# Eight experts of a sparse feed-forward layer: from tiles of 128 rows with a float32 first layer to chunks of 320 rows with split operands in both layers

## The chip, the cores and the metric

One core of one Trainium2 chip runs the whole program. The metric is device time in microseconds (us), the median of three executions: 958.7 us before, with 956.77 and 960.28 as the lowest and the highest.

## The reference

The input is an image of 32 x 32 positions with 384 channels, 1024 tokens. Three blocks follow one another, each added to its input:

```python
x = x + _L0_conv_ref(_gn(x), ...)        # 12 heads, with relative positions
t = t + _L1_attn_ref(_ln_t(t), ...)      # 12 heads
t = t + _L1_ffn_ref(_ln_t(t), ...)       # 8 experts, each token goes to 2
```

The third is what the change is about:

```python
topv, topi = jax.lax.top_k(probs, 2)     # per token, of 8 experts
for e in range(8):
    h = relu(xr @ w1[e].T + b1[e])       # 384 -> 1536
    y = h @ w2[e].T + b2[e]              # 1536 -> 384
    out = out + tok_w[:, e:e+1] * y
```

All of it is float32. The reference computes every expert for every token and weights most of the results with zero; the kernel computes only the 2048 rows (token, expert) that count. Worked out with the reference on its own inputs, the experts get 229, 203, 278, 238, 285, 200, 305 and 310 rows.

## The kernel before, in words

The program is written by engine: each engine has its own instruction stream, and semaphores order them. TensorE (PE) multiplies, VectorE (DVE), ScalarE (ACT) and GpSimd (POOL) work elementwise, SyncE (SP) issues most transfers; ACT and POOL issue some.

The two attention blocks are left as they are by the change, but for writes of zeros on SP's queue. Behind the second, each of eight token tiles is projected (L779), added to the stream `t` (L1005), normalized on DVE (L1007 to L1012, result `tn`), turned by PE (L796) and multiplied with the gate (L802). DVE then ranks the experts of each token and computes a row number for each (token, expert) pair, `where_i` (L1017 to L1064). POOL scatters `tn` to DRAM by these numbers, 16 indirect transfers (L592), so that the rows of one expert lie together in `xs_dram`. While that goes on PE runs 47 multiplications whose results nobody reads (`busy`, L822).

The experts then run. Each expert starts at a multiple of 128 rows, so it takes the rows' number rounded up to tiles of 128. For a tile, PE turns the rows (`turn`, L838, three transposes), ACT copies them out of the bank (`xT`, L1200), and PE computes the first layer in float32 (L857): 12 hidden chunks times 3 input chunks, 36 matrix multiplications of 128 moving columns, each of which the profile lists as two. ACT adds the bias and the ReLU (L1220), DVE rounds the result to the reduced format float32r (`h_hi`, L1082, a cast) and takes the remainder (`h_lo`, L1084). The second layer (L868) is computed in float32r with three products in place of one, high with high, high with the weight's low part, low with high: 36 multiplications of 384 moving columns. DVE adds the bias (`ysb`, L1088), and ACT stores the result twice, to `ys_dram` and `low_dram` (L1192, L1193); in the last expert only once (L1196).

SP loads the weights of expert e+1 as soon as expert e's first tile is done, `w2` in three pieces (L332), then `w1` in three (L327), 768 KB each. POOL splits `w2` of every expert but the first into a high part (L602, 12 casts) and a low part (L606, 12 subtractions); for the first expert ACT and DVE do it (L1185, L1069). `w1` needs no splitting.

At the end POOL gathers each token's two rows (L612): those of the token's first expert from `low_dram`, which it can do once the seventh expert is stored, and those of the second from `ys_dram` after the last store. DVE adds them to `t` (L1094), and SP stores the output (L515).

Of the kernel before, what the change touches and what calls it, by code (L numbers as in the profile page):

```python
# [8 lines left out]
I32 = mybir.dt.int32  # L9
# [27 lines left out]
TILES = 2 * TT + NE - 1  # L37
# [25 lines left out]
ZERO_DMAS = NH - 4  # L63
ZERO = -(-(TILES + 2) // ZERO_DMAS)
FILLED = ZERO_DMAS * ZERO


def build_program(nc, a):

    ctx = ExitStack()  # L70
    with ctx:
# [11 lines left out]
        xs_dram = nc.dram_tensor("xs", [FILLED * P, C], F32).ap()  # L83
        low_dram = nc.dram_tensor("low", [(TT + ZERO_DMAS * ZERO // 2) * P, C], F32).ap()
        ys_dram = nc.dram_tensor("ys", [FILLED * P, C], F32).ap()
# [3 lines left out]
        xnT = sb("xnT", [P, KT, N])  # L89
# [29 lines left out]
        put, t_end = placed(-(-nc.sbuf_base // 32) * 32)  # L119
# [4 lines left out]
        w2_raw0, w1_0 = put("w2_raw0", [P, HC, C]), put("w1_0", [P, KT, HID])  # L124
        low0, _ = placed(first_start)

        start = first_end[0]
# [36 lines left out]
        low1, _ = placed(start)  # L164
        w2_raw = [w2_raw0, raw("w2_raw1", [P, HC, C])]
        w2_lo = [low0("w2_lo0", [P, HC, C], F32R), low1("w2_lo1", [P, HC, C], F32R)]
        w1 = [w1_0, raw("w1_1", [P, KT, HID])]
        put, moe_end = placed(raw_end[0])
        w2_hi = [None, put("w2_hi1", [P, HC, C], F32R)]
        gather_put, _ = placed(moe_end[0])  # L170
        w2_hi[0] = put("w2_hi0", [P, HC, C], F32R)
        h_f = put("h_f", [P, HC, P])
        gy = gather_put("gy", [P, 2, TT, C])
        tn_put, _ = placed(moe_end[0])
        h_hi = put("h_hi", [P, HC, P], F32R)
        h_lo = put("h_lo", [P, HC, P], F32R)
        tn = tn_put("tn", [P, TT, C])
        gate_put, _ = placed(moe_end[0])
        cm = gate_put("cm", [P, TT, NE, NE])
        cm2 = gate_put("cm2", [P, TT, NE, NE])  # L180
        xs = put("xs", [P, C])
        xT = put("xT", [P, KT, P])
        ysb = put("ysb", [P, C])
        b1c = [put(f"b1c{i}", [P, HC]) for i in range(2)]
        b2c = [put(f"b2c{i}", [P, C]) for i in range(2)]
        lg = put("lg", [P, TT, NE])
# [4 lines left out]
        above = put("above", [P, NE, NE])  # L191
# [5 lines left out]
        ntile = put("ntile", [P, NE])  # L197
        cum = put("cum", [P, NE + 1])
        cum_i = put("cum_i", [P, NE + 1], I32)
        slot = put("slot", [P, TT, NE])  # L200
        where = put("where", [P, 2, TT])
        where_i = put("where_i", [P, 2, TT], U32)
        wts = put("wts", [P, 2, TT])
# [68 lines left out]
        ld_b = [sem(f"ld_b{i}") for i in L2]  # L272
        w2_hi_ok = [sem(f"w2_hi{i}") for i in L2]
        w2_ok = [sem(f"w2_ok{i}") for i in L2]
        x_ld = sem("x_ld")
        x_mm = sem("x_mm")
        x_ok = sem("x_ok")
        h_mm = sem("h_mm")
        h_f_ok = sem("h_f_ok")
        h_h_ok = sem("h_h_ok")  # L280
        h_l_ok = sem("h_l_ok")
        y_mm = sem("y_mm")
# [13 lines left out]
        def f(ap):  # L296
            return ap.bitcast(F32)
# [13 lines left out]
        def piece1(w, q):  # L311

            return w[:, :, q * WN:(q + 1) * WN]

        def piece2(w, q):
            return w[:, q * WC:(q + 1) * WC, :]

# [5 lines left out]
        def load_expert(eng, e, b):  # L323
            first, second = (a[w][bass.ds(e, 1)].rearrange("e (k p) n -> p (e k) n", p=P) for w in ("w1", "w2"))
            def load_first():
                for q in range(WQ):
                    eng.dma_start(piece1(w1[b], q), piece1(first, q)).then_inc(ld_1[b][q], 16)  # L327

            if e < 1:
                load_first()  # L330
            for q in range(WQ):
                eng.dma_start(piece2(w2_raw[b], q), piece2(second, q)).then_inc(ld_1[b][WQ + q], 16)  # L332
            if e >= 1:
                load_first()
# [9 lines left out]
        def _(sp):  # L344
# [150 lines left out]
            for dst, name in ((first[:], "low"), (above[:], "above")):  # L495
                sp.dma_start(dst, a[name]).then_inc(ld_g, 16)
# [778 lines left out]
```

## Time and profile before

| what | us |
|---|---|
| three executions | 956.77, 958.7, 960.28 |
| median | 958.7 |
| span of the profiled execution, first to last instruction | 956.6 |
| PE busy of the span | 894.7 (94%) |
| DVE busy | 494.0 (52%) |
| ACT busy | 326.5 (34%) |
| POOL busy | 459.7 (48%) |

The profiled execution's own time stands only as its span; the median of the runs lies 2.1 us above it. Busy times of PE include overlap of one multiplication with the next, since the end of a pipelined multiplication is modelled. What one multiplication costs in a row of them is therefore read from the distance of two starts, not from its length.

### The profile page before, as it was taken

The numbers are of one execution on the slowest core, as the hardware profiler recorded it, in microseconds if no ns is written. First come the engines' busy times: TensorE is split into PE (matmuls) and PEld (weight loads), VectorE is DVE, ScalarE is ACT, GpSimd is POOL, SyncE is SP. The second block draws the span as 40 slices with busy tenths as digits, with TensorE's granted clock in tenths as the row PEclk, the third lists the DMA queues.
The fourth block names the chain that finished last, engine by engine and source line by source line (L and its number), as shares of the span: only waits on it lengthen the run. The fifth ranks groups of instructions, "written<-read, shape, count | busy, mean of one in ns | idle before, by whom it ended". The sixth has DMA issues, their size and how long they took to land. (4 is left out here: it accounts for less than half of the span.)

```text
span 956.6 us, 18024 instructions
## 1 busy us (share of the span) xinstructions
PE 894.7 (94%) x6139; PEld 687.4 (72%) x6140; DVE 494.0 (52%) x858; ACT 326.5 (34%) x561; POOL 459.7 (48%) x359
## 2 busy tenths in 40 slices
PE   4998999999999899999999998979999999999991
PEld 3565677777765445666666556659999999999991
DVE  5336767767761636787878625604333233243234
ACT  0221345454455222465554642102223222222230
POOL 0000467867778210476767740381564565565303
PEclk9999999999999999999999998989999999999996
DMA  6148455444441030346576326521762652743314
GB/s 220 23 160 280 132 140 138 108 102 124 105 100 35 6 88 1 81 126 195 154 213 204 77 73 213 197 99 33 248 216 70 250 194 86 255 172 108 100 32 140
DMA packets 74528, 126.66 MB, mean 132 GB/s; under 512 B 14424, under 2 KB 52312, under 8 KB 74480
## 3 DMA queue, kind: packets, MB, share of 16 engines
q1 hardware_dynamic: 63312, 108.04, 37.5%
q10 hardware_dynamic: 9120, 11.74, 3.7%
q0 software_dynamic: 2048, 6.29, 2.1%
q8 instruction: 25, 0.41, 0.2%
q14 instruction: 23, 0.19, 0.1%
HBM read 65.70 MB, written 30.97 MB: 101 GB/s over the span
## 5 line engine op out<-in xcount | busy, mean ns | idle before, releaser
L953 DVE TENSOR_REDUCE mhalf<-ps 128x1 f32<-128x512 f32 x384 | 243.7, 681 | 96.7 <-PE ps L657 92.7
L1142 ACT ACTIVATE prob<-ps 128x1024 f32<-128x1024 f32 x192 | 190.4, 1026 | 201.4 <-PE ps L678 97.9
L537 POOL TENSOR_TENSOR qf<-qf,prob 128x1024 f32<-128x1024 f32 x79 | 188.4, 2385 | 16.2 <-POOL qf L537 8.0
L857 PE MATMUL ps<-xT,w 128*128 128x128 f32 x1440 | 165.9, 277 | 1.4 <-ACT xT L1200 1.4
L857 PEld LDWEIGHTS ps<-xT,w 128*128 128x128 f32 x1440 | 165.1, 194 | 2.1 <-issue 2.1
L657 PE MATMUL ps<-km,qm 96*128 96x512 f32 x384 | 143.9, 452 | 7.2 <-DVE mhalf L953 6.0
L668 PE MATMUL ps<-qa,ka 97*128 97x512 f32 x384 | 145.8, 423 | 2.4 <-issue 1.8
L1220 ACT ACTIVATE h_f<-ps,b1c 128x128 f32<-128x128 f32 x240 | 68.6, 369 | 215.9 <-PE ps L857 161.3
L657 PEld LDWEIGHTS ps<-km,qm 96*128 96x128 f32 x384 | 112.8, 320 | 30.3 <-DVE mhalf L953 12.9
L1082 DVE CAST h_hi<-h_f 128x512 fp32r<-128x512 f32 x60 | 37.1, 618 | 137.6 <-ACT h_f L1220 137.3
L678 PE MATMUL ps<-prob,va 128*32 128x256 f32 x1536 | 107.5, 385 | 0.0
L668 PEld LDWEIGHTS ps<-qa,ka 97*128 97x128 f32 x384 | 68.9, 190 | 48.2 <-ACT prob L1142 27.6
L602 POOL CAST w_hi<-w_raw 128x384 fp32r<-128x384 f32 x84 | 47.5, 606 | 103.0 <-DMA w_raw<-in_w 103.0
L533 POOL TENSOR_TENSOR qf<-prob 128x1024 f32<-128x1024 f32 x24 | 57.4, 2392 | 78.3 <-ACT prob L1142 78.3
L606 POOL TENSOR_TENSOR w_lo<-w_raw,w_hi 128x384 fp32r<-128x384 f32 x84 | 91.8, 1122 | 0.0
L556 POOL COPY va<-vf 128x256 f32 (+1 forms) x24 | 9.5, 398 | 159.5 <-DVE vf L936 103.9
L868 PE MATMUL ps<-w_hi,h_hi 128*128 128x384 f32 x240 | 82.0, 342 | 1.2 <-DVE h_lo L1084 1.2
L868 PE MATMUL ps<-w_lo,h_hi 128*128 128x384 f32 x240 | 80.4, 335 | 0.0
L868 PE MATMUL ps<-w_hi,h_lo 128*128 128x384 f32 x240 | 80.4, 335 | 0.0
L670 PE MATMUL ps<-qb,eb 128*128 128x512 f32 x192 | 76.4, 398 | 0.0
L963 DVE RECIPROCAL rec<-vsb 128x64 f32<-128x64 f32 x96 | 49.7, 534 | 39.2 <-ACT vsb L1150 39.2
L678 PEld LDWEIGHTS ps<-prob,va 128*32 128x32 f32 x1536 | 40.3, 109 | 41.3 <-issue 21.9
(132 smaller groups left out, 924.1 us busy)
## 6 DMA issues: line engine op xcount, KB each, us to landing
w<-in_w SPq DMA_DIRECT2D x24, 768.0 KB, 11.8
w_raw<-in_w SPq DMA_DIRECT2D x24, 768.0 KB, 7.6
qa<-parts SPq DMA_DIRECT2D x72, 128.0 KB, 2.4
ka<-parts SPq DMA_DIRECT2D x72, 128.0 KB, 2.4
qb<-heads SPq DMA_DIRECT2D x12, 512.0 KB, 3.5
xs<-zero SPq DMA_DIRECT2D x8, 768.0 KB, 3.7
xs<-xs ACTq DMA_DIRECT2D x22, 192.0 KB, 2.4
ys<-ysb ACTq DMA_DIRECT2D x17, 192.0 KB, 2.7
```

The costliest lines, as they stand in the source:

```text
L533: pool.tensor_tensor(acc[b], prob[:, 0, :], prob[:, 1, :], ALU.add).then_inc(a_ok[L], 1)
L537: pool.tensor_tensor(acc[b], acc[b], prob[:, n % NP, :], ALU.add).then_inc(a_ok[L], 1)
L606: pool.tensor_tensor(w2_lo[b][:, c, :], w2_raw[b][:, c, :], f(w2_hi[b][:, c, :]), ALU.subtract).then_inc(w2_ok[b], 1)
L657: mm(ps[:, MAX_BANK[i], :], qm[b][0:kr, qt:N:TT], km[b][0:kr, half * HALF:(half + 1) * HALF], start=True, stop=True).then_inc(sm_ok[L], 1)
L668: last = mm(out, ka[b][0:97, s * P:(s + 1) * P], qa[b][0:97, cols], start=True, stop=(L == 1))
L670: last = mm(out, eb[:, s * P:(s + 1) * P], qb[b][:, cols], start=False, stop=True)
L678: last = mm(ps[HD * r:HD * (r + 1), OUT_BANK, half * QUARTER:(half + 1) * QUARTER], lhs, src[:, r * QUARTER:(r + 1) * QUARTER], start=star ...
L857: last = mm(ps[:, g, c % HG * P:(c % HG + 1) * P], w1[b][:, k, c * P:(c + 1) * P], xT[:, k, :], start=(k == 0), stop=(k == KT - 1))
L868: last = mm(ps[:, 6, 0:C], h[:, c, :], w[:, c, :], start=(c == 0 and n == 0), stop=(c == HC - 1 and n == 2))
L953: v.tensor_reduce(mhalf[:, b, qt, half:half + 1], ps[:, MAX_BANK[i], :], AX.X, ALU.max).then_inc(mx_ok[L], 1)
L1142: act.activation(prob[:, s % NP, :], ps[:, 3 + 2 * (s % 2):5 + 2 * (s % 2), :].rearrange("p a b -> p (a b)"), ACT.Exp).then_inc(p_ok[L], 1)
L1220: last = act.activation(h_f[:, c, :], ps[:, g, c % HG * P:(c % HG + 1) * P], ACT.Relu, bias=b1c[b][:, c:c + 1])
```

## The change

The experts take chunks of a fixed width of 320 rows, and the rows of an expert start where those of the one before end. Row 320 of an expert would open a second chunk. A chunk has three row groups for the second layer: two of 128 and one of 64. Both layers are computed with split operands: `w1` is now split as well (ACT the high part, DVE the low part, in 12 slices for each expert, woven into the chunk of the expert before), and so is the turned input (`xT_hi` by ACT from the bank, `xT_lo` by DVE). The high part of the activations is no longer cast by DVE: ACT runs its ReLU a second time from the same bank. POOL now splits `w2` of all eight experts, the first one ahead of its scatter. The loads of the inputs move from ACT's queue to SP's; the stores of a chunk's result are issued during the next chunk.

PE, the new order of the two layers, in which the second runs four hidden chunks behind the first:

```diff
+            def turn(n):
                 pe.wait_ge(x_ld, 16 * n + 16)
-                wait(pe, x_ok, n)
+                for sub in range(SUBS):
+                    ...
+                    for k in range(KT):
+                        last = pe.transpose(ps[:, bank, k * P:(k + 1) * P], xs[:, sub, k * P:(k + 1) * P], ident[:])
+                    last.then_inc(x_mm, 1)
+            def first_layer(j, b, c, width):
+                if c == 0:
+                    pe.wait_ge(x_ok, j * SUBS + SUBS)
+                    pe.wait_ge(w1_ok, j * HC + HC)
+                pe.wait_ge(h_f_ok, j * HC + c + 1)
+                for k in range(KT):
+                    for n, (w, x) in enumerate(((layer1(w1_hi, b), xT_hi), (layer1(w1_hi, b), xT_lo), (layer1(w1_lo, b), xT_hi))):
+                        last = mm(ps[:, c % BANKS, 0:width], w[:, k, c * P:(c + 1) * P], x[:, k, 0:width], ...)
+                last.then_inc(f_mm, 1)
+            def second_layer(j, b, c, turns, width):
+                ...
+                pe.wait_ge(w2_ok[b], turns * HC + c + 1)
+                pe.wait_ge(h_lo_ok, j * HC + c + 1 + F_RING)
+                for sub in range(EVEN):
+                    for n, (part, w) in enumerate(((h_hi, w2_hi[b]), (h_hi, w2_lo[b]), (h_lo, w2_hi[b]))):
+                        last = mm(ps[:, 4 + sub, 0:C], part(c, rows), w[:, c, :], ...)
+                if width == WIDE:
+                    # 64 rows of the high and 64 of the low part side by side
+                    for n, w in enumerate((w2_hi[b], w2_lo[b])):
+                        last = mm(ps[:, 4 + EVEN, 0:C], h[:, c % H_RING, EVEN * P:EVEN * P + 2 * REST], w[:, c, :], ...)
+                last.then_inc(s_mm, 1)
+            def chunk(j, b, turns, width):
+                for c in range(HC + LAG):
+                    if c < HC:
+                        first_layer(j, b, c, width)
+                    if c == HC - 1:
+                        turn(j + 1)
+                    if c >= LAG:
+                        second_layer(j, b, c - LAG, turns, width)
```

ACT and DVE in a chunk (`WEAVE` puts two slices of the next expert's `w1` behind each of the hidden chunks 4 to 9):

```diff
+            # ACT
+                for c in range(HC):
+                    act.wait_ge(f_mm, ...); act.wait_ge(h_lo_ok, ...); act.wait_ge(s_mm, ...)
+                    act.activation(h_f[:, c % F_RING, 0:width], ps[:, c % BANKS, 0:width], ACT.Relu, bias=b1c[b][:, c:c + 1])
+                    act.activation(h_hi(c, slice(0, width)), ps[:, c % BANKS, 0:width], ACT.Relu,
+                                   bias=b1c[b][:, c:c + 1]).then_inc(h_f_ok, 1)
+                    if e < NE - 1:
+                        for n in WEAVE.get(c, ()):
+                            high_slice(e + 1, n, again)
+                    if c in STORE_AT:        # 8, 9, 10, 11: the stores of the chunk before
+                        ...
+                        store_y(STORE_AT.index(c), row)
+                high_x(j + 1)
+                ...  # ytop: 64 rows of the low part moved down from the bank
+            # DVE
-                            v.tensor_copy(h_hi[:, cs, :], h_f[:, cs, :]).then_inc(h_h_ok, 1)
-                            v.tensor_tensor(h_lo[:, cs, :], h_f[:, cs, :], f(h_hi[:, cs, :]), ALU.subtract).then_inc(h_l_ok, 1)
+                for c in range(HC):
+                    v.wait_ge(h_f_ok, j * HC + c + 1 + BANKS)
+                    v.tensor_tensor(h_lo(c, rest), h_f[:, c % F_RING, rest], f(h_hi(c, rest)), ALU.subtract)
+                    v.tensor_tensor(h_lo(c, even), h_f[:, c % F_RING, even], f(h_hi(c, even)), ALU.subtract).then_inc(h_lo_ok, 1)
+                    if e < NE - 1:
+                        for n in WEAVE.get(c, ()):
+                            low_slice(e + 1, n, j * HC + HC + n + 1, again)
+                low_x(j + 1)
+                v.wait_ge(s_mm, j * HC + 2 * HC)
+                v.wait_ge(ld_b[b], 32 * (e // 2 + 1))
+                v.wait_ge(y_st, j * 64 + 128)
+                ...  # three bias additions, one addition of ytop, then y_free
```

SP and POOL:

```diff
-                        if L == 1:
-                            for out, at, size in ((xs_dram, 0, ZERO), (ys_dram, ...), (low_dram, ...)):
-                                sp.dma_start(tiles[...], zero[:]...).then_inc(zero_st, 16)
+            # ahead of the first attention block
+            for out, at in ((xs_dram, 2 * N), (ys_dram, 2 * N), (low_dram, N)):
+                sp.dma_start(out[at:ROWS, :]..., zero[:]...).then_inc(zero_st, 16)
+            # in expert e, once its last chunk has got so far
+                    sp.wait_ge(s_mm, end * HC + WC);      load_second(sp, e + 2, b, 0)
+                    sp.wait_ge(s_mm, end * HC + 2 * WC);  load_second(sp, e + 2, b, 1)
+                    sp.wait_ge(f_mm, end * HC + HC);      # load_first, three pieces
+                    sp.wait_ge(s_mm, end * HC + HC);      load_second(sp, e + 2, b, 2)
+            # POOL, ahead of the scatter
+            pool.wait_ge(st_ok[1], TT * NH)
+            split_second(0)
```

The DVE instructions between the count of rows and `where_i` are six (a product, a sum, then the old L1061 to L1064) where they were eleven; what tells the engines where chunks start is computed behind `where_i`, in 14 small instructions.

## Rows read from the trace of the kernel before

**Rows 1.** The page: the span.
```profile
span 956.6 us, 18024 instructions
```

**Rows 2.** Windows: start:end, length, busy us per engine, granted clock, DMA share, GB/s.
```profile
576.00:593.00 17.00, 13.95 (x59) 9.75 (x58) 9.85 (x30) 3.76 (x12) 0.00 (x0) 0.80 0.47 159
658.00:936.00 278.00, 278.00 (x2109) 277.58 (x2107) 95.26 (x133) 72.44 (x247) 128.87 (x152) 1.00 0.44 151
```

**Rows 3.** Timeline of PE, expert tiles: start, length, engine, line, names, shapes, count.
```profile
639.89 9.98 PE L857 MATMUL ps<-xT,w 128*128 128x128 f32 x72 [1.45 <-ACT xT L1200]
...
651.85 0.33 PE L868 MATMUL ps<-w_hi,h_lo 128*128 128x384 f32 x1
...
657.74 8.20 PE L857 MATMUL ps<-xT,w 128*128 128x128 f32 x72
665.78 0.49 PE L838 MATMUL ps<-ident,xs 128*128 128x128 f32 x3
...
921.36 8.20 PE L857 MATMUL ps<-xT,w 128*128 128x128 f32 x72
```

**Rows 4.** Costliest groups: out<-in, shapes, count | busy us, mean ns | idle before.
```profile
L868 PEld LDWEIGHTS ps<-w_hi,h_lo 128*128 128x128 f32 x240 | 45.1, 188 | 0.0
L1220 ACT ACTIVATE h_f<-ps,b1c 128x128 f32<-128x128 f32 x240 | 68.6, 369 | 215.9 <-PE ps L857 161.3 <-issue 54.6
L1200 ACT ACTIVATE xT<-ps 128x384 f32<-128x384 f32 x21 | 10.7, 509 | 36.2 <-PE ps L838 36.2
L1082 DVE CAST h_hi<-h_f 128x512 fp32r<-128x512 f32 x60 | 37.1, 618 | 137.6 <-ACT h_f L1220 137.3
L1084 DVE TENSOR_TENSOR h_lo<-h_f,h_hi 128x512 fp32r<-128x512 f32 x60 | 55.4, 923 | 2.1
L1088 DVE TENSOR_TENSOR ysb<-ps,b2c 128x384 f32<-128x384 f32 x20 | 11.2, 558 | 77.8 <-PE ps L868 77.8
L602 POOL CAST w_hi<-w_raw 128x384 fp32r<-128x384 f32 x84 | 47.5, 606 | 103.0 <-DMA w_raw<-in_w 103.0
L606 POOL TENSOR_TENSOR w_lo<-w_raw,w_hi 128x384 fp32r<-128x384 f32 x84 | 91.8, 1122 | 0.0
```

**Rows 5.** Timeline of PE in an attention head: float32r with 512 moving columns.
```profile
252.32 0.39 PE L668 MATMUL ps<-qa,ka 97*128 97x512 f32 x1
...
253.27 0.64 PE L657 MATMUL ps<-km,qm 96*128 96x512 f32 x2
```

**Rows 6.** Timeline behind the last tile: ACT's stores, POOL's first and last gather.
```profile
937.11 0.83 ACTq L1196 DMA_DIRECT2D ys<-ysb  x2
940.24 1.22 POOL L612 DMA_INDIRECT gy<-ys,where_i  x1 [34.26 <-SPq L512]
...
949.28 0.94 POOL L612 DMA_INDIRECT gy<-ys,where_i  x1 [0.30 <-issue]
```

**Rows 7.** Timeline of DVE at three places: ranking, first tile, a split of POOL's beside it.
```profile
607.77 0.22 DVE L1053 TENSOR_TENSOR cm<-ps,above 128x64 f32<-128x64 f32 x1 [1.02 <-PE ps L829]
...
609.53 0.23 DVE L1061 TENSOR_TENSOR slot<-ps,cum 128x64 f32<-128x64 f32 x1
...
645.72 4.89 DVE L1082 CAST h_hi<-h_f 128x512 fp32r<-128x512 f32 x1 [29.79 <-ACT h_f L1220]
...
662.26 0.69 DVE L1084 TENSOR_TENSOR h_lo<-h_f,h_hi 128x512 fp32r<-128x512 f32 x1
...
692.19 1.37 DVE L1084 TENSOR_TENSOR h_lo<-h_f,h_hi 128x512 fp32r<-128x512 f32 x1
```

**Rows 8.** DMA issues: names, queue, kind, count, KB each, median us to landing.
```profile
w<-in_w SPq DMA_DIRECT2D x24, 768.0 KB, 11.8
w_raw<-in_w SPq DMA_DIRECT2D x24, 768.0 KB, 7.6
xs<-xs ACTq DMA_DIRECT2D x22, 192.0 KB, 2.4
qb<-heads SPq DMA_DIRECT2D x12, 512.0 KB, 3.5
```

**Rows 9.** Timeline of SP's queue: the first expert's weights, first issues.
```profile
568.69 1.53 SPq L327 DMA_DIRECT2D w<-in_w  x3
```

More of the change, by code:

```diff
@@ L36 @@
 WC = HC // WQ
-TILES = 2 * TT + NE - 1
+WIDTHS = (320,) * NE
+WIDE = max(WIDTHS)
+SUBS = 3
+EVEN = 2
+REST = WIDE - EVEN * P
+LAG = 4
+BANKS = 4
+F_RING = 3
+H_RING = 6
+SLICE = KT * HID // HC
+REACH = KT * HID + SLICE
+WEAVE = {4: (0, 1), 5: (2, 3), 6: (4, 5), 7: (6, 7), 8: (8, 9), 9: (10, 11)}
+STORE_AT = (8, 9, 10, 11)
+ROWS = 2 * N + SUBS * P
+CHUNKS = 2 * NE
+STEPS = 4
+RULES = {"bounds": NE * STEPS, "numbers": (CHUNKS + 1) * (NE + 1), "ahead": (CHUNKS + 1) * NE, "minus": NE}
+BEGIN, ROW, START = 0, NE + 1, 2 * NE + 2
+TABLE = START + CHUNKS + 1
 UNITS = (((0, 0), (1, 0), (2, 0), (0, 1), (1, 1), (2, 1)), ((0, 0), (0, 1), (1, 0), (1, 1), (2, 0), (2, 1)))
@@ L190, in build_program @@
         first = put("first", [P, NE, NE])
-        above = put("above", [P, NE, NE])
+        rules = put("rules", [P, sum(RULES.values())])
+        at_rule = dict(zip(RULES, np.cumsum([0, *RULES.values()]).tolist()))
+        bounds, numbers, ahead, minus = (rules[:, at_rule[n]:at_rule[n] + RULES[n]] for n in RULES)
+        passed = put("passed", [P, NE, STEPS])
+        begun = put("begun", [P, CHUNKS + 1, NE + 1])
+        within = put("within", [P, CHUNKS + 1, NE])
+        spot = put("spot", [P, CHUNKS + 1, NE])
         m8 = put("m8", [P, TT])
@@ new lines, in _ @@
+            own(v.tensor_tensor(passed[:], count.unsqueeze(2).broadcast_to([P, NE, STEPS]),
+                                bounds.rearrange("p (e s) -> p e s", s=STEPS), ALU.is_gt))
+            own(v.tensor_reduce(steps[:], passed[:], AX.X, ALU.add))
+            own(v.tensor_tensor(fold[:], first[:], steps[:].unsqueeze(1).broadcast_to([P, NE, NE]), ALU.mult))
+            own(v.tensor_reduce(table[:, BEGIN:BEGIN + NE], fold[:], AX.X, ALU.add))
+            own(v.tensor_tensor(table[:, NE:NE + 1], table[:, NE - 1:NE], steps[:, NE - 1:NE], ALU.add))
@@ new lines, in _ @@
+            marks = [P, CHUNKS + 1, NE]
+            own(v.tensor_tensor(begun[:], numbers.rearrange("p (n e) -> p n e", e=NE + 1),
+                                table[:, BEGIN:BEGIN + NE + 1].unsqueeze(1).broadcast_to([P, CHUNKS + 1, NE + 1]), ALU.is_ge))
+            own(v.tensor_tensor(within[:], begun[:, :, 0:NE], begun[:, :, 1:NE + 1], ALU.subtract))
+            own(v.tensor_tensor(steps[:], table[:, BEGIN:BEGIN + NE], minus, ALU.mult))
+            own(v.tensor_tensor(steps[:], steps[:], row, ALU.add))
@@ new lines, in _ @@
+            v.memset(ysb[:], 0.0).then_inc(y_free, 1)
+            for n in range(HC):
+                low_slice(0, n, n + 1, None)
+            low_x(0)
+            for e in range(NE):
+                begin = v.value_load(table_i[0:1, BEGIN + e:BEGIN + e + 1], min_val=e, max_val=CHUNKS - 1)
+                end = v.value_load(table_i[0:1, BEGIN + e + 1:BEGIN + e + 2], min_val=e + 1, max_val=CHUNKS)
+                with v.Fori(begin, end) as j:
+                    chunk(j, e, WIDTHS[e], v.snap(begin < j) if e < NE - 1 else None)
@@ L1236, in constants @@
     low = np.broadcast_to(np.tril(np.ones((NE, NE)), -1), (P, NE, NE))
-    above = np.broadcast_to(np.array([-1] + [i * P for i in range(1, NE)]), (P, NE, NE))
+    chunk = np.arange(CHUNKS + 1)[:, None]
+    width = np.array(WIDTHS)
+    bounds = width[:, None] * np.arange(STEPS) - (np.arange(STEPS) == 0)
+    rules = np.concatenate([bounds.ravel(), np.broadcast_to(chunk, (CHUNKS + 1, NE + 1)).ravel(),
+                            (chunk * width).ravel(), -width])
     return {
```

386 lines of the change are left out of this document (220 added, 166 removed).

## The prediction

> **What bounds the kernel now.** I read the page first: the span is 956.6 us [rows 1], and of the engines PE has 94% of it and the next 52% (the table above). Then the windows: from 658 to 936 us PE is busy for all 278.00 us at a granted clock of 1.00, that is 2.4 GHz, while DVE has 95, ACT 72 and POOL 129 us [rows 2]. The expert stage is bound by PE and by nothing else, so what the change does to the number of columns that PE pushes sets its worth, as long as the other engines, which get far more work, stay under it. Then PE's timeline for the cost of one tile [rows 3], the costliest groups for what the other engines pay, and the timelines of the stage's two edges, ranking and scatter ahead of it, store and gather behind it.
>
> The expert loop runs from 639.89 us to its last tile's end. Tiles are (921.36 - 657.74) / 18 = 14.65 us apart, so the last ends at 936.0, and the loop takes 296.1 us [rows 3]. The counts 229, 203, 278, 238, 285, 200, 305, 310 make 2+2+3+2+3+2+3+3 = 20 tiles, the 20 of DVE's bias addition [rows 4]. In a tile the first layer takes 665.78 - 657.74 = 8.04 us; the second goes at (657.74 - 651.85) / 34 = 0.1732 us a multiplication, 6.24 us for 36; transposes and handovers are the remaining 0.37 [rows 3].
>
> **PE's part of the change.** No expert has over 320 rows, so there are 8 chunks. First layer: 12 x 3 x 3 = 108 float32r multiplications of 320 columns. The trace has none of that width. 384 columns cost 0.1732 us [rows 3]; 512 columns (253.27 - 252.32) / 4 = 0.2375 [rows 5]. Scaled down from 384 it is 0.1444, from 512 0.1484, and a column for each cycle at 2.4 GHz would be 0.1333. I take 0.1444, the nearest row: 15.6 us. Second layer: 12 x (2 x 3 + 2) = 96 multiplications at 0.1732, 16.6 us. Nine transposes and the handovers: between 0.4 and 3 x 0.37, I take 1.0. A chunk is 33.2 us, eight are 265.8. The first tile of today is 1.8 us longer in its first layer (9.98 against 8.20), since PE has been idle before it; I keep that: 267.6. **Loop: -28.5 us**, with the bounds of the width 108 x 8 x (-0.0111 to +0.0040), so -9.6 to +3.5 about it. Most of the gain is the first layer, 160.8 us for 20 tiles against 125 for 8 chunks; the second stays as it is, 124.7 against 133, because it is filled up to 320 rows.
>
> **Does another engine pass 33.2 us a chunk?** ACT: a ReLU of 320 columns lies between 0.369 (128) and 0.509 (384) [rows 4], 0.47; 24 of them 11.3 us, 12 slices of `w1` at 0.51 6.1, four copies 2.0, four store issues at 0.42 [rows 6] 1.7: 21.1. Its idle time put to "issue", 54.6 us for 20 tiles [rows 4], contains its loads of loop bounds into registers; even 5 us of that in each chunk leaves it at 26. DVE: `h_lo` of 256 and of 64 columns by 0.23 (64) and 0.69 (512) [rows 7] is 0.43 + 0.23, 7.9 us for 12; 12 slices of 384 at 0.56 6.7; three input parts 1.6, four additions at the end 2.2: 18.4. POOL's split per expert is 12 x (0.606 + 1.122) = 20.7 [rows 4], as before.
>
> DVE and POOL slow each other: the same subtraction takes 0.69 with POOL idle and 1.37 beside its split [rows 7], mean 0.923 [rows 4], one third more, with POOL busy 46% of the stage [rows 2]; so beside POOL it is 1.73 times as long. With POOL busy 20.7 of 33.2 us the 14.6 us of DVE that read only SBUF grow by 14.6 x 0.62 x 0.73 = 6.6, DVE is at 25. It fits, and the cast that goes takes 37.1 us [rows 4] out of the pair's dispute.
>
> If the two excluded each other wholly, the pair would be taken 14.6 + 20.7 = 35.3 us a chunk, more than PE's 33.2 (rival g); the 1.37, which is 0.69 more where a POOL instruction has 0.606 or 1.122, bears that out in part. The Trainium skill has the rule for it, and it speaks against this change: "SBUF — State Buffer", Who interferes with whom, says that a VectorE instruction with two SBUF inputs and a GpSimd instruction that reads SBUF contend, and that the later one waits for the whole of the first. The 1.37 agrees in direction.
>
> **Order inside a chunk.** PE's step of one hidden chunk is 9 x 0.1444 + 8 x 0.1732 = 2.7 us, in the first four 1.3. PE may be four banks ahead of ACT, and the second layer four hidden chunks behind the first; ACT's 0.94 or, with slices, 2.0 to 2.8 us, and DVE's 0.66 or 1.8 (3.1 beside POOL) stay within that. At a chunk's end PE needs the next input after its last four and a half second-layer steps, 5 x 1.39 = 6.9 us, for three copies, three subtractions: 2 to 3 us. The y addition (2.2 us behind the last multiplication) is needed only at the next chunk's second layer, 5 x 1.3 = 6.5 us later. I cost the handover at nothing; if ACT's register loads ate the cover it would be 1 to 2.5 us a chunk.
>
> **Loads.** SP asks for `w1` of expert e+2 some 6 us before the chunk of e ends, in a queue that reads x and is behind one `w2` piece; ACT needs it 6.6 us into the next chunk, 12 us later, its last third 10 us after that, against 11.8 us to landing [rows 8]. Hidden; without the cover some 2 us a chunk. An expert's 4.7 MB every 33.2 in place of 36.6 us, on a DMA share of 0.44 [rows 2]. The zeros on SP's queue move from the second attention block to the first 30 us and shrink from 8 times 8 tiles of 192 KB to 2176 rows of 1.5 KB, 12.6 to 3.3 MB; PE does not wait for them now: nothing, bounds -1 and +1.
>
> **The start.** `where_i` is ready earlier by (609.53 - 607.77) - 2 small instructions of 0.25 [rows 7] = -1.25. The first input is 576 KB where it was 192: 2.4 us, 512 KB takes 3.5 [rows 8]: +1.1. Six more transposes and the last third's copy and subtraction: +1.3, bounds 0.5 and 2.5. ACT's and DVE's slices of the first `w1`, 12 x 0.51 and 12 x 0.56, lie beside POOL's scatter. POOL's new split of expert 0 does not: its weights are asked for first now, where the old order starts at 568.69 [rows 9], and 7.6 us later [rows 8] they land, at 576, and for 17 to 21 us POOL works where DVE normalizes the stream; it was idle there, DVE busy 9.85 of 17 us [rows 2]. At 1.73 that is +7 at most, but PE sets the pace of the later tiles: I take +2, bounds 0 and 8. Sum +3.2.
>
> **The end.** Behind the last multiplication four DVE additions in place of one, +1.7, and four store issues in place of two, +0.8. Today the first gather of `ys` follows 940.24 - 936.0 = 4.2 us behind; it becomes 6.7. New is that POOL has just then gathered from `low_dram`: the seventh expert is stored only in steps 8 to 11 of the last chunk and lands about 4 us before its end; eight gathers at (949.28 - 940.24) / 7 = 1.29 [rows 6] are done 6.3 behind it. Just hidden; +2.5, bounds 1.5 and 5.5.
>
> **Sum.** -28.5 + 3.2 + 2.5 = -22.8: a span of 933.8 from 956.6. The median of the runs lies 2.1 above the profiled span: 936 us.
>
> **Rivals.**
> (a) Handover stalls: at each chunk's start ACT has its copy of `ytop`, three register loads and the ReLU of four waiting banks. For: the "issue" idle. Against: 6.5 us of cover. 1 to 2.5 us in 8 chunks: 944 to 956, middle 950.
> (b) Edges dearer: the split of expert 0 costs its full 8, the gathers 3 more: 945.
> (c) Cheaper: 0.139 a multiplication, -4.7, and the split of expert 0 hidden, -2: 929.
> (d) Weight loads bound a narrower multiplication, so that 320 columns cost 0.1732 too. For: a load takes 188 ns there [rows 4], more than the 173 ns between two. Against: in today's first layer each multiplication has a load of its own as well, and they come every 8.04 / 72 = 0.112 us. 108 x 0.0288 x 8 = +25: 961.
> (e) The other side: DVE becomes the bound, standing still for all of POOL's split, as its cast once did for 4.89 us in the first tile [rows 7]. 18.4 + 20.7 = 39.1 us a chunk, +47: 983. It is slower than before from 33.2 + 22.8 / 8 = 36.1 us on. Against: the 25 us worked out above.
> (f) The change does not do what it says: an expert passes 320 rows and takes a ninth chunk, +33: 969. The largest is 310.
> (g) DVE and POOL exclude each other and their sum is the bound: 35.3 - 33.2 = 2.1 us a chunk, +17: 953.
>
> **Chances.** Forecast 0.55 (its own range 929 to 943), (a) 0.14, (b) 0.10, (c) 0.12, (d) 0.03, (e) 0.02, (f) 0.01, (g) 0.03. A measurement tells 0.3%, 2.9 us, from no change. Faster is all of the forecast, (b), (c), (g) and most of (a): 0.92; within 0.3% 0.02; slower 0.06. The range of 8 in 10 runs from 926 to 951.
>
> **What would show it.** Right: starts of the first layer's multiplications 0.144 apart, chunks 33.2 apart, PE without idle time between them, DVE near 25 us a chunk, PE's first expert multiplication at 643, the last gather's start 15.7 behind the loop's end. Wrong: PE idle at a chunk's start behind ACT or DVE (a), or in hidden chunks 4 to 9 behind `h_lo` (e); `tn` subtractions of over 0.48 us behind 576 (b); spacing of 0.17 (d).

## The result, and the profile after

The changed kernel takes 948.2 us (median of six executions, 947.3 to 953.2) where the kernel before takes 958.2 (six executions, 956.8 to 960.3): the ratio is 0.991, with a 95% interval of 0.989 to 0.993. The forecast was 936 us with a range of 926 to 951. The sign is right and the time lies inside the range, but of the 22 us that were forecast 10 came. The search is therefore for some 12 us. They can be found in the profiled execution itself, which spans 945.7 us where the working gave 933.8.

The page of after, its head and four of its costliest groups (columns as in the groups of before):

```profile
span 945.7 us, 17499 instructions
PE 874.0 (92%) x5629; PEld 666.7 (70%) x5629; DVE 573.6 (61%) x1071; ACT 388.6 (41%) x621; POOL 475.1 (50%) x383
...
PEclk9999999999999999999999998898999999999975
...
L947 PE MATMUL ps<-w_hi,h 128*128 128x384 f32 x384 | 115.3, 341 | 0.6 <-DVE h L1214 0.6
...
L1365 ACT ACTIVATE h_f<-ps,b1c 128x320 f32<-128x320 f32 x96 | 50.7, 528 | 88.4 <-PE ps L935 81.1
L1212 DVE TENSOR_TENSOR h<-h_f,h 128x64 fp32r<-128x64 f32 x96 | 40.7, 424 | 59.8 <-ACT h L1367 59.2
```

The span answers to [rows 1], the groups to [rows 4]. From its first expert multiplication on PE waits for DVE 0.6 us. The 96 narrow subtractions have a mean of 0.424 us where one by itself takes 0.23; one of them alone takes 4.55 (experiment three). DVE is slower beside POOL, and PE hardly notices. The row of the granted clock ends in 7 and 5. The slice of the 7 runs from 898 to 922 us, while the experts should still be at full work. That is the first sign of where the time is.

Windows of after (start:end, length, busy us of PE, its weight loads, DVE, ACT, POOL, then the granted clock, DMA share, GB/s): a middle chunk, the last full one, and what is left behind it. They answer to [rows 2]:

```profile
701.80:735.40 33.60, 33.60 (x216) 33.59 (x214) 24.68 (x44) 17.66 (x40) 20.49 (x26) 1.00 0.57 195
869.80:903.40 33.60, 33.60 (x215) 33.49 (x212) 9.96 (x31) 12.70 (x28) 0.00 (x0) 1.00 0.09 30
903.40:922.50 19.10, 9.79 (x51) 9.50 (x49) 1.96 (x5) 2.25 (x5) 7.63 (x8) 0.73 0.40 120
```

A chunk in the middle is what the working said it would be: PE is busy for all of it, and of 33.6 us DVE has 24.7 (forecast 25), POOL 20.5 (20.7), ACT 17.7 (21 to 26). The last line is the find: of the last 19.1 us of the stage PE works 9.8, at a mean granted clock of 0.73. The same view in finer steps, from the wait on:

```profile
912.90:916.50 3.60, 3.60 (x15) 3.60 (x16) 1.40 (x3) 1.31 (x3) 2.34 (x3) 0.51 0.56 161
916.50:922.50 6.00, 6.00 (x36) 5.87 (x34) 0.00 (x0) 0.00 (x0) 0.00 (x0) 1.00 0.14 36
```

For 3.6 us PE works at 0.51, 1.2 GHz, with 15 multiplications where 6.0 us at 1.00 hold 36.

PE's timeline in after, answering to [rows 3] (start, length, engine, line, names, shapes, count, and in brackets the idle time ahead and what ended it): the start of the stage, a turn of the next input in a middle chunk, the turn in the last chunk with what follows it, the last multiplication:

```profile
640.08 0.63 PE L935 MATMUL ps<-xT_hi,w_hi 128*128 128x320 f32 x1 [0.99 <-DVE xT_lo L1202]
...
643.57 0.31 PE L935 MATMUL ps<-xT_lo,w_hi 128*128 128x320 f32 x1
...
649.05 0.41 PE L947 MATMUL ps<-w_hi,h 128*128 128x384 f32 x1 [0.63 <-DVE h L1214]
...
668.19 1.15 PE L925 MATMUL ps<-ident,xs 128*128 128x128 f32 x9
...
912.87 2.18 PE L925 MATMUL ps<-ident,xs 128*128 128x128 f32 x9 [9.31 <-DMA xs<-xs]
914.70 0.67 PE L947 MATMUL ps<-w_hi,h 128*128 128x384 f32 x1
915.17 0.52 PE L947 MATMUL ps<-w_lo,h 128*128 128x384 f32 x1
...
922.35 0.34 PE L952 MATMUL ps<-w_lo,h 128*128 128x384 f32 x1
```

The turn begins at 668.19 in the first chunk and then 33.6 us later in each one up to 869.80, with no wait ahead of it. In the last chunk it stands for 9.31 us, and what ends the wait is the landing of `xs`: the next input, which behind the last chunk nobody reads. Then nine transposes take 2.18 us where they took 1.15, and the multiplications behind them start 0.32 to 0.47 apart, not 0.17, until 916.5.

Why that input came late stands on the queues. SP's timeline in after, its last input loads:

```profile
849.56 59.17 SPq L560 DMA_DIRECT2D xs<-xs  x2
908.33 0.41 SPq L560 DMA_DIRECT2D xs<-xs  x1
```

ACT's timeline in after, the first and the last of the four stores of the seventh expert's result in the last chunk:

```profile
895.64 0.40 ACTq L1352 DMA_DIRECT2D ys<-ysb  x1
...
903.66 0.49 ACTq L1355 DMA_DIRECT2D low<-ysb  x1
```

(The first row of SP puts two issues together, from the first at 849.56 to the second at 908.33.) The two loads are neighbours in SP's program but for one statement: at the end of expert 6 SP waits until the seventh expert's result is stored, so that it can release POOL's gathers from `low_dram`; only then does it enter the last expert's loop and ask for the next input. The change moved the input loads from ACT's queue to SP's, and moved the stores to the hidden chunks 8 to 11 of the next chunk. By the order of the program neither would hurt alone (neither was run alone); together they chain PE's turn in hidden chunk 11 to a store that is issued in hidden chunk 11. The last store is issued at 903.66 and lands at 905.8, SP asks at 908.33, the input lands at 912.87.

The tail, POOL's timeline in after (answering to [rows 6]):

```profile
906.09 0.99 POOL L696 DMA_INDIRECT gy<-low,where_i  x1 [48.11 <-SPq L588]
...
914.91 0.95 POOL L696 DMA_INDIRECT gy<-low,where_i  x1 [0.30 <-issue]
929.53 0.94 POOL L696 DMA_INDIRECT gy<-ys,where_i  x1 [13.68 <-SPq L590]
...
938.28 0.94 POOL L696 DMA_INDIRECT gy<-ys,where_i  x1 [0.30 <-issue]
```

The first gather from `ys_dram` starts 7.0 us behind the last multiplication's end (922.5), the last one 15.8 (forecast 6.7 and 15.7). The low gathers are done 6.7 us before that end, not 6.3 behind it, but only because PE stood still meanwhile.

### The profile page after: what moved, and what is told of

It reads as the page before. It is cut to its first block and busy times, and to the rows that moved or that the text cites. A ratio compares the mean times of both kernels' runs of the same rounds, so it can differ in the third digit from the quotient of the medians.

```text
span 945.7 us, 17499 instructions
## 1 busy us (share of the span) xinstructions
PE 874.0 (92%) x5629; PEld 666.7 (70%) x5629; DVE 573.6 (61%) x1071; ACT 388.6 (41%) x621; POOL 475.1 (50%) x383
## 3 DMA queue, kind: packets, MB, share of 16 engines
q1 hardware_dynamic: 54416, 104.24, 36.6%
## 5 line engine op out<-in xcount | busy, mean ns | idle before, releaser
L947 PE MATMUL ps<-w_hi,h 128*128 128x384 f32 x384 | 115.3, 341 | 0.6 <-DVE h L1214 0.6
L676 POOL TENSOR_TENSOR w_lo<-w_raw,w_hi 128x384 fp32r<-128x384 f32 x96 | 104.5, 1117 | 0.0
L672 POOL CAST w_hi<-w_raw 128x384 fp32r<-128x384 f32 x96 | 51.4, 575 | 102.2 <-DMA w_raw<-in_w 102.2
L935 PE MATMUL ps<-xT_hi,w_hi 128*128 128x320 f32 x288 | 89.7, 311 | 1.0 <-DVE xT_lo L1202 1.0
L935 PE MATMUL ps<-xT_hi,w_lo 128*128 128x320 f32 x288 | 89.6, 311 | 0.0
L935 PE MATMUL ps<-xT_lo,w_hi 128*128 128x320 f32 x288 | 89.3, 310 | 0.0
L1365 ACT ACTIVATE h_f<-ps,b1c 128x320 f32<-128x320 f32 x96 | 50.7, 528 | 88.4 <-PE ps L935 81.1
L1212 DVE TENSOR_TENSOR h<-h_f,h 128x64 fp32r<-128x64 f32 x96 | 40.7, 424 | 59.8 <-ACT h L1367 59.2
L947 PEld LDWEIGHTS ps<-w_hi,h 128*128 128x128 f32 x384 | 71.6, 189 | 0.9 <-issue 0.9
```

The lines of the kernel that those rows point to most:

```text
L672: pool.tensor_copy(w2_hi[b][:, c, :], w2_raw[b][:, c, :]).then_inc(w2_hi_ok[b], 1)
L676: pool.tensor_tensor(w2_lo[b][:, c, :], w2_raw[b][:, c, :], f(w2_hi[b][:, c, :]), ALU.subtract).then_inc(w2_ok[b], 1)
L935: last = mm(ps[:, c % BANKS, 0:width], w[:, k, c * P:(c + 1) * P], x[:, k, 0:width], start=(k == 0 and n == 0), stop=(k == KT - 1 and n == 2))
L947: last = mm(ps[:, 4 + sub, 0:C], part(c, rows), w[:, c, :], start=(c == 0 and n == 0), stop=(c == HC - 1 and n == 2))
```

## The experiments

**One: the order of the wait.** The wait for the seventh expert's stores moves behind the last expert's loads on SP; nothing else changes. The second kernel adds DVE's cast again and takes ACT's second ReLU out, the third makes the chunks as wide as this input's experts need.

```diff
 # e1_order, SP
-                if e == NE - 2:
-                    sp.wait_ge(y_st, end * 64 + 128)
+                if e == NE - 1:
+                    sp.wait_ge(y_st, begin * 64 + 128)
                     sp.sem_inc(low_all, 1)
 # e2_cast, as e1_order, and on ACT and DVE
-                    act.activation(h_hi(c, ...), ps[...], ACT.Relu, bias=...).then_inc(h_f_ok, 1)
+                    v.tensor_copy(h_hi(c, slice(0, width)), h_f[:, c % F_RING, 0:width]).then_inc(h_h_ok, 1)
 # e3_widths, as e1_order, and
-WIDTHS = (320,) * NE
+WIDTHS = (256, 256, 320, 256, 320, 256, 320, 320)
```

> The changed kernel, and on SP's queue alone one thing moved: the wait for the stores of the seventh expert (which releases the gather from low_dram) stands behind the input load of the eighth expert's loop, not ahead of it. Theory A (the order on SP's queue): in the changed kernel PE stood 9.31 us in the last chunk for its next input, since the load was issued only at 908.33 us, behind that wait; then it ran 2 us at the low clock. Both go: 11.3 us less, 937 us, and PE has no idle time in the last chunk. Rival B (the load of 576 KB is late by itself, because of its size or of the stores beside it): the wait stays at least in half, 943 us or more. Rival C (the end is bound by POOL's gathers, the time is given back there): 946 us or more.

Measured: 940.3 us (938.2 to 944.2), ratio 0.979 (0.976 to 0.982). PE's timeline of this kernel, the turn in the last chunk and the end:

```profile
646.63 0.63 PE L935 MATMUL ps<-xT_hi,w_hi 128*128 128x320 f32 x1 [0.99 <-DVE xT_lo L1202]
...
910.04 1.15 PE L925 MATMUL ps<-ident,xs 128*128 128x128 f32 x9
...
917.79 0.34 PE L952 MATMUL ps<-w_lo,h 128*128 128x384 f32 x1
```

The wait is gone and so is the slow stretch behind it. From the turn to the last start it is now 7.75 us (917.79 - 910.04), and was 9.48 (922.35 - 912.87). So the moved wait cost 9.47 us of standing (912.87 - 903.40) and 1.73 of low clock, 11.2 in all. The whole loop, from the first expert multiplication, is 271.3 us where it was 282.4. This profiled execution came to the experts 6.6 us later than that of after (646.63 against 640.08; 4.2 arise before the last projection and 3.3 in the projections, at a granted clock of 0.76 for 0.87, and some of it comes back behind them; up to there the two programs are the same), which is why its span is 942.4 and the comparison is made by stages.

By ratios the kernel gained 0.012, some 11.5 us, with 3 us either way by the intervals; the stages give 11.2 less 1.3, for the end became dearer. POOL's timeline of this kernel:

```profile
912.73 0.99 POOL L696 DMA_INDIRECT gy<-low,where_i  x1 [48.03 <-SPq L588]
...
920.28 4.41 POOL L696 DMA_INDIRECT gy<-low,where_i  x1 [0.30 <-issue]
...
926.24 0.94 POOL L696 DMA_INDIRECT gy<-ys,where_i  x1 [0.30 <-issue]
```

DVE's timeline of it, beside the long row:

```profile
920.61 3.25 DVE L1246 SCALAR_TENSOR_TENSOR t<-gy,wts,t 128x384 f32<-128x384 f32 x6
```

The first gather from `ys_dram` now starts 8.45 us behind the last start of PE (926.24 - 917.79), and was 7.18 (929.53 - 922.35): it waits for nothing but its own queue ("issue"), so POOL's low gathers bind. One of them takes 4.41 us where the others take 0.95, and beside it DVE adds six gathered tiles without a gap. Here only their times speak for it that the two belong together; experiment five bears it out.

> As e1_order, but the high part of the activations is made by DVE's cast again, and ScalarE runs one ReLU for each hidden chunk. Theory A (PE is the bound in every chunk, with room on both engines): DVE gains some 5 us of work a chunk, from 24.5 to about 30 of 33.6, ScalarE loses 6; the time is that of e1_order within 1 us, 937. Rival B (the cast and POOL's split collide, and DVE gets late for PE): 0.5 to 2 us a chunk, 941 to 953.

Measured: 938.2 us (936.2 to 945.1), ratio 0.977 (0.975 to 0.979), against 0.979 without the cast: no difference that can be told. The window of a middle chunk of `e1_order`:

```profile
674.84:708.44 33.60, 33.60 (x215) 33.59 (x213) 24.10 (x44) 17.68 (x40) 19.37 (x25) 1.00 0.57 194
```

And of this kernel:

```profile
675.00:708.60 33.60, 33.60 (x215) 33.59 (x214) 28.56 (x56) 12.89 (x28) 19.22 (x25) 1.00 0.57 194
```

DVE works 4.5 us a chunk more, ACT 4.8 less, the chunk is 33.60 us long in both. So the second activation from the bank, the part of the change that spares DVE the cast, buys nothing at this width: DVE had 9 us of slack a chunk and still has 5.

> As e1_order, but experts with up to 256 rows (the first, second, fourth and sixth) take chunks of 256 rows, so their third row group falls away. Theory A (PE's columns set the time): a narrow chunk is 108 multiplications of 256 columns at 0.8 x 0.1463 = 0.117 us, 72 of 384 at 0.1745 and 1.05 for transposes, 26.3 us for 33.6: four times 7.3, 29 us less, 908 us. Rival B (below some 30 us a chunk another engine or the weight loads are the bound: POOL's split is 20.7 us an expert, DVE has about 22, each expert brings 4.7 MB): half of it, 922 us, and PE idle behind POOL, DVE or DMA.

Measured: 910.2 us (909.7 to 911.0), ratio 0.948 (0.946 to 0.950). A middle chunk of 256 rows takes 26.4 us and one of 320 still 33.6; PE is busy for all of both. Four chunks by 7.2 are 28.8, and the kernel is 30.1 faster than `e1_order` by median. The window of a narrow chunk of this kernel:

```profile
664.66:691.05 26.39, 26.39 (x191) 26.39 (x190) 19.09 (x28) 16.01 (x39) 20.91 (x25) 1.00 0.71 247
```

POOL's timeline of it, the low gather that is stretched again, and the gather queued behind:

```profile
886.74 4.06 POOL L696 DMA_INDIRECT gy<-low,where_i  x1 [0.30 <-issue]
...
892.36 0.95 POOL L696 DMA_INDIRECT gy<-ys,where_i  x1 [0.30 <-issue]
```

That PE is still the bound at 26.4 us a chunk, with POOL at 20.9 and the DMAs at a share of 0.71, says how far the other engines are from it. The widths fit these inputs' counts (256 rows hold the 229, 203, 238 and 200); with others an expert over its width takes a second chunk.

**Two: is the early release of the low gathers worth its place?** SP releases them only together with those from `ys_dram`; the input load is then free as well.

```diff
 # e4_late_low, SP
-                if e == NE - 2:
-                    sp.wait_ge(y_st, end * 64 + 128)
-                    sp.sem_inc(low_all, 1)
             sp.wait_ge(y_st, end * 64 + 128)
+            sp.sem_inc(low_all, 1)
             sp.sem_inc(y_all, 1)
```

> The changed kernel without SP's early wait: the gather from low_dram is released only with the one from ys_dram, after the last store. Theory A: PE does not stand in the last chunk (-11.3 us), but POOL's eight gathers of 1.26 us move behind the last store, +7 to +10 on the end: 944 to 947 us. Rival B (the early gather is worth nothing, since it ends just ahead of the last store): 938 us, as e1_order.

Measured: 947.1 us (946.6 to 947.9), ratio 0.987 (0.984 to 0.991). PE has no wait in the last chunk: from its first expert multiplication (641.01) to its last start (912.28) it is 271.3 us. But all sixteen gathers now stand behind the last store, POOL's timeline of this kernel:

```profile
919.44 1.00 POOL L693 DMA_INDIRECT gy<-low,where_i  x1 [60.31 <-SPq L586]
...
928.25 0.95 POOL L693 DMA_INDIRECT gy<-low,where_i  x1 [0.30 <-issue]
929.51 0.95 POOL L693 DMA_INDIRECT gy<-ys,where_i  x1 [0.30 <-issue]
```

The release costs PE 11.2 us where it stands in the change and saves the tail 10. Left out it gives the one for the other, and the time is about the same. It is the order that was wrong, not the wait.

**Three: what the split of the first expert's `w2` does.** The change puts it ahead of the scatter, where the forecast charged it with 2 us. Here it goes behind the scatter.

```diff
 # e5_split_back, POOL
-            pool.wait_ge(st_ok[1], TT * NH)
-            split_second(0)
             ... # the scatter
-            for e in range(1, NE):
+            for e in range(NE):
                 split_second(e)
```

> The changed kernel, but POOL splits the first expert's second weights behind its scatter, not ahead of it, so that POOL is idle while DVE normalizes the stream. Theory A (from the trace of the changed kernel: the stage from the last attention product to the ranking took 33.29 us where it was 32.74): 0.5 us is won there, nothing is lost later, 947.5 us. Rival B (the forecast's term): 2 us are won, 946. Rival C: the splits of experts 0 and 1 are late for PE, the first chunks wait: 950 us or more.

Measured, in one execution, so without an interval: 965.9 us, span 964.0, 18 us more than the change. DVE's timeline in this kernel:

```profile
643.32 21.20 DVE L1210 TENSOR_TENSOR h<-h_f,h 128x64 fp32r<-128x64 f32 x1 [4.17 <-ACT h L1365]
664.44 0.41 DVE L1212 TENSOR_TENSOR h<-h_f,h 128x256 fp32r<-128x256 f32 x1
```

POOL's, from the scatter's last indirect transfer on:

```profile
629.69 0.97 POOL L684 DMA_INDIRECT xs<-tn,where_i  x1 [0.30 <-issue]
630.66 1.85 POOL L672 CAST w_hi<-w_raw 128x384 fp32r<-128x384 f32 x4
...
660.60 3.83 POOL L676 TENSOR_TENSOR w_lo<-w_raw,w_hi 128x384 fp32r<-128x384 f32 x4
```

And PE's:

```profile
665.00 0.66 PE L945 MATMUL ps<-w_hi,h 128*128 128x384 f32 x1 [16.13 <-DVE h L1212]
```

One subtraction of 64 columns, 0.23 us of work, stood for 21.20: from 643.32 to the end of POOL's run at 664.4. That run is six pieces of split without a gap, directly behind the scatter. The 4.89 of [rows 7] fits the same reading: it ends at 650.6, and POOL's run of then at 650.3. So does a 4.55 us instruction in the change, DVE's and POOL's timeline of after:

```profile
644.01 4.55 DVE L1212 TENSOR_TENSOR h<-h_f,h 128x64 fp32r<-128x64 f32 x1 [4.17 <-ACT h L1367]
644.53 3.95 POOL L676 TENSOR_TENSOR w_lo<-w_raw,w_hi 128x384 fp32r<-128x384 f32 x4
```

Both waits are short where what is left of the run is short. With the first expert's split added to it, the run is twice as long, PE's cover of four hidden chunks is used up, and PE stands for 16.13 us, with a granted clock of 0.50 behind it (665 to 668). That is over the 950 of the expectation's rival C, but not for its reason: the splits were not late, DVE was. So the early split, which looked like a cost, is what keeps the change from losing these. A DVE subtraction that reads one of its inputs from PSUM (`xT_lo`, three at 637.68 in 1.48 us) took its usual time inside the same run. The Trainium skill, "SBUF — State Buffer", Who interferes with whom, says that VectorE and GpSimd share a pair of ports, and that the first to issue holds it for the whole instruction. One POOL instruction takes at most 1.0 us here; the row shows a wait over some thirty of them, and the row decides.

**Four: does every run of POOL do that?** From the kernel of experiment one, POOL begins the split of expert 1 only after PE's fifth hidden chunk, when DVE is at work already.

```diff
 # e9_hold, POOL, behind the scatter
+            pool.wait_ge(f_mm, HC + 5)
             for e in range(1, NE):
                 split_second(e)
```

> As e1_order, but POOL begins to split the second expert's weights only when PE has done the fifth hidden chunk of the first chunk, so that its run of 24 instructions starts from idle and beside DVE's work, not behind its scatter without a gap. In e5_split_back one subtraction of 64 columns stood 21.20 us, until POOL's run behind the scatter ended. Theory A (a run of POOL's that begins before DVE asks, and has no gap, keeps DVE out to its end; one that begins from a wait does not): no DVE subtraction in the first chunk above 1.5 us, PE's wait of some 0.6 us goes, 938 us or 0.6 less. Rival B (in the first chunk DVE is always kept out until POOL is done): a DVE instruction of over 10 us, PE stands, 945 to 955 us.

Measured: 939.6 us (939.1 to 946.3), ratio 0.982 (0.977 to 0.987). DVE's timeline of this kernel where POOL begins, at 649.17:

```profile
648.82 0.23 DVE L1213 TENSOR_TENSOR h<-h_f,h 128x64 fp32r<-128x64 f32 x1 [0.76 <-ACT h L1368]
...
650.14 0.58 DVE L1213 TENSOR_TENSOR h<-h_f,h 128x64 fp32r<-128x64 f32 x1 [0.76 <-ACT h L1368]
...
651.30 2.66 DVE L1196 TENSOR_TENSOR w_lo<-w_raw,w_hi  x2
653.88 1.03 DVE L1213 TENSOR_TENSOR h<-h_f,h 128x64 fp32r<-128x64 f32 x1
654.83 1.25 DVE L1215 TENSOR_TENSOR h<-h_f,h 128x256 fp32r<-128x256 f32 x1
```

Beside this run no DVE instruction takes over 1.4 us: the two engines alternate, and both become slower (POOL's four subtractions 4.7 us in place of 3.8). The time of the kernel does not change, since the long subtraction was hidden: PE had waited 0.63 us behind it in after, and in the profiled execution of `e1_order`, where it took 4.50, not at all. Here PE waits for DVE twice, 0.39 and 0.40 us, at 673.6 and 675.6 beside the slowed subtractions, so nothing is won by holding POOL back. What decides between waiting for one instruction and for a whole run is not settled. The runs show the long wait only in the run that follows the scatter without a gap (before, after and `e5_split_back`: 4.9, 4.6 and 21.2 us), and none in those that begin after a wait. But POOL's beginning differs in two ways there: it comes from a wait, and it finds DVE in the middle of the experts' subtractions; the two were not taken apart.

**Five: what the last expert's useless turn costs, and what bounds the end.** Three kernels on top of `e3_widths`. The first neither loads, turns nor splits the input behind the last expert's chunk (with one chunk in the last expert nobody reads that input). The second issues the stores of a chunk earlier in the next, so that the low gathers are over before the end. The third does both.

```diff
 # e7_widths_no_turn: PE, ACT, DVE, SP
-                    if c == HC - 1:
+                    if c == HC - 1 and more:        # more: e < NE - 1
                         turn(j + 1)
 # e10_early_store
-STORE_AT = (8, 9, 10, 11)
+STORE_AT = (2, 3, 4, 5)
 # e11_early_no_turn: both
```

> As e3_widths, and in the last expert the next input, which nobody uses, is neither loaded nor turned nor split (with this routing the last expert has one chunk). Theory A (PE is the bound of the last chunk): nine transposes of 0.9 to 1.15 us less, 909 us. Rival B (the end is bound by POOL, whose gathers from low_dram come just ahead of the last ones): no change, 910 us.

Measured: 910.5 us (910.0 to 915.6), ratio 0.951 (0.946 to 0.955). No gain. PE ends earlier by 0.95 us, counted from its first expert multiplication (242.20 us to the last start, against 243.15), and the first gather from `ys_dram` starts 8.9 behind that in place of 8.1. The gathers' queue, not PE, sets the end.

> The kernel with the order mended and chunk widths 256, 256, 320, 256, 320, 256, 320, 320 (910.2 us); the one change: the stores of a chunk's result are issued behind hidden chunks 2 to 5 of the next chunk in place of 8 to 11, so the seventh expert is stored some 15 us earlier and POOL's eight gathers of low are over before the last multiplication. Theory A (the end is set by POOL: one low gather, stretched to 4.06 us beside DVE's additions, and the ys gathers queued directly behind it at 892.36): no low gather stretched, first ys gather behind a wait for the stores' landing, about 1.3 us earlier: 908.5 to 909.5. Theory B (the landing of the last stores sets the end all the same): no change, 910. Theory C (stores earlier take DVE or ACT time where a chunk begins and PE waits): 0.5 to 2 us a chunk, over 913.

Measured: 911.7 us (905.6 to 915.3), ratio 0.950 (0.946 to 0.954). The median says nothing: the executions of this kernel spread over 10 us. The stage can be read all the same. POOL's timeline of this kernel:

```profile
865.34 1.00 POOL L696 DMA_INDIRECT gy<-low,where_i  x1 [28.85 <-SPq L588]
...
874.77 1.17 POOL L696 DMA_INDIRECT gy<-low,where_i  x1 [0.30 <-issue]
893.40 0.95 POOL L696 DMA_INDIRECT gy<-ys,where_i  x1 [17.46 <-SPq L590]
```

The low gathers run from 865 to 876 beside single subtractions of DVE, and none takes over 1.17 us; DVE's eight additions take 4.31 us later, with POOL idle. The first gather from `ys_dram` waits for the stores again, 6.82 us behind PE's last start (886.58) where it was 8.11 (892.36 - 884.25): the 1.3 us that the expectation gave. So the gather is stretched only where DVE's run of additions lies beside it, as the two times in `e1_order` suggested. PE's stage is as long as before (243.27 us from first to last start, 243.15 in `e3_widths`), so theory C is out. In the total the 1.3 us don't show: the profiled execution came to the experts 2.2 us later (643.31 against 641.10).

> As the run before, and the input behind the last expert's is neither loaded, turned nor split (nobody reads it). With one chunk in the last expert this changes no result. With the low gathers gone from the end, the 1.15 us of transposes in the last chunk should now count in full, where they counted nothing at 910.5: theory A 907.5 to 908.5, theory B (end bound elsewhere): the same as the run before.

Measured: 908.0 us (904.7 to 914.0), ratio 0.948 (0.945 to 0.951). In the stage the turn now counts in part: 242.2 us from first to last start where `e10_early_store` has 243.3, but 7.2 behind it to the first gather where that has 6.8, so 0.7 us are won of 1.1. It is the fastest kernel by median, by 2.2 us over `e3_widths`, but their ratios, 0.9480 and 0.9483, don't tell them apart.

## Why the prediction fell short

**The step that failed: the part on loads, which puts them down as "Hidden".** The working looked at the weights' loads on SP's queue and at when they land. It said that this queue reads the input as well, and did not ask what else stands ahead of the last input load. The instruction that did was in the change, though not in the excerpt of it that stands ahead of the prediction: the wait that lets POOL begin its low gathers. Even the numbers were there: the part on the end says that the seventh expert is stored "only in steps 8 to 11 of the last chunk and lands about 4 us before its end", and in the kernel PE turns the next input in step 11. One sentence more, that SP waits for the first before it loads the second, would have asked for this sum, here with the measured times: 2.1 us until the store has landed, 2.5 to SP's issue, 4.5 of load, against a turn that is due as the last store is issued. The term was put at nothing; it is 9.3 us of standing, and 11.2 with the low clock behind it (0.51 for 3.6 us). `e1_order` takes it away by moving the one statement.

**The other terms, against the profiled execution.**

| term | forecast | measured |
|---|---|---|
| loop: wait of the last turn and low clock | 0 | +11.2 |
| loop: eight chunks | 265.8, and 1.8 in the first | 268.8 (33.6 each), and 2.4: +3.6 |
| start of the experts | +3.2 (643.1) | +0.2 (640.08) |
| end, behind the last multiplication | 23.1 | 23.2 |

They add up: 11.2 + 3.6 - 3.0 + 0.1 = 11.9 us, from 933.8 to 945.7. That the chunks and the start miss by about the same in opposite directions is luck, and so is it that the time lies in the range: the term that took half of the gain was in none of its bounds.

*The chunk* was mis-sized by 1.2%. The first layer's 320 columns cost 0.1465 us (31 starts from 643.57 to 648.11) where 0.1444 was scaled down from the 384 columns of [rows 3]: 0.23 us a chunk. The second layer takes 0.177 us a multiplication in the eight hidden chunks where it alternates with the first, in place of the 0.1732 of [rows 3], another 0.24; the turn, 0.90 for 1.0, gives 0.1 back.

*The start* was dearer on paper. The five instructions fewer ahead of `where_i` gave what was forecast (1.58 us from the count to its end, where it was 2.85). POOL's split of expert 0 beside DVE's normalization cost 0.55 us in the stage from projection to ranking (33.29 for 32.74) and not 2: two of the eight `tn` subtractions took 1.13 and 1.16 us in place of 0.48, but PE's projections set the pace, the reason the forecast gave for taking 2 from bounds of 0 and 8. The two executions compared have nearly the same granted clock there, 0.87 and 0.88; others took from 30.2 (0.95, `e5_split_back`) to 36.6 us (0.76, `e1_order`), so this term is the least certain. From `where_i` to the first expert multiplication the larger input and its turn cost 1.4 and not 2.4. The remaining 0.5 lies mostly ahead of all of this, where the execution of after was 0.45 us earlier.

*The end* came out at its number, 7.0 us to the first gather for 6.7. But it did so with the fault present. The claim that the low gathers are "just hidden" fell as soon as PE no longer stood still: in `e1_order` they end 8.0 us behind PE and not 6.3, since one of them is stretched by 3.5 us beside DVE, and the first gather behind them comes 8.3 us behind PE's end and not 6.7. Without that stretch they would have been done 4.5 us behind it, and hidden as the forecast had it. The Trainium skill, "SBUF — State Buffer", Who interferes with whom, infers that VectorE operations on two tensors leave GpSimd's making of descriptors alone, while copies hold it up. Here 4.41 us for 0.95 stand beside additions of two SBUF tensors with a scalar factor; the measurement decides.

**What held.** PE bounds the stage: 33.60 of 33.60 us busy, DVE 24.7 against 25 forecast with its factor of 1.73 for work beside POOL, POOL 20.5 against 20.7. ACT's 17.7 is under the 21 that were worked out, though a ReLU of 320 columns takes 0.528 us and not 0.47; four store issues, 1.7 us of the 21, do not count as busy. Rivals (e), (f) and (g) are out by the same windows, and (d) by the 0.1465 us between two starts. Rival (a), stalls at each chunk's start, is out too: there are none in seven turns. A stall in the last chunk alone was in no rival; the time falls among (a)'s 944 to 956, but not for (a)'s reason. (b) is out as well, since the two edges took 3 us less in sum than forecast, and so is (c), whose 0.139 us a multiplication was 0.1465. The fear behind (e) has something to it, as `e5_split_back` shows: DVE can stand still for all of a POOL run, but only there and once, not in every chunk.

## What to carry to other kernels

When a transfer moves to another engine's queue, read that queue from top to bottom around its new place, in the last turn of the loop above all, and for each wait ahead of it ask who ends it and when; a wait that is early enough for its own purpose may be too late for its neighbour. A change to a bound engine's work should be sized by that engine's columns (here 30 us lay in not multiplying empty rows, and nothing in moving a cast from one engine with time to spare to another), and an end that is paced by a queue of gathers must be looked at again after each gain, because the order of who is late turns.

## What the runs showed of the hardware

- A DVE subtraction with both inputs in SBUF stood for 21.20 us, until a gap-free run of POOL's casts and subtractions behind a scatter was over; beside runs that begin after a wait the same instruction takes up to 1.06 us and no subtraction of DVE over 1.4. Why the one differs from the other is open. A subtraction with one input in PSUM was not held up inside the long run (three in 1.48 us).
- An indirect gather that POOL issues took 4.41, 4.39, 4.06 and 3.89 us in `e1_order`, `e9_hold`, `e3_widths` and `e7_widths_no_turn` in place of 0.95, each time beside DVE's gap-free additions with two SBUF inputs. With single DVE instructions beside it, it was at most 1.17.
- After 9.3 us in which PE waited, its multiplications of 384 columns started 0.32 to 0.47 us apart for 2 us, at a granted clock of 0.51 (1.2 GHz), and then 0.17 again at 1.00; transposes and multiplications together added 1.7 us to the wait.
